# Graph network on one core: the node stage subtracts no row mean in its second residual layer's normalisation and multiplies by gamma in one wide instruction

**Profiler page.** One profiled execution on the slowest core, in us unless ns is written; L12 is line 12 of the kernel. 1 busy time (PEld: TensorE's weight loads), 2 busy tenths in 40 slices (PEclk: granted clock), 3 DMA queues, 4 the chain that ended last, 5 costly groups with the idle time before them and its releaser, 6 DMA issues. The chain is left out here.

```text
span 4230.3 us, 49000 instructions
## 1 busy us (share of the span) xinstructions
PE 2899.9 (69%) x12128; PEld 1933.6 (46%) x12128; DVE 3478.3 (82%) x8156; ACT 2509.0 (59%) x5535; POOL 2568.4 (61%) x2300
## 2 busy tenths in 40 slices
PE   5877777777742788745465455478888885777775
PEld 3555455554530344444455344345555554444443
DVE  4999999999986888668788699677777785788886
ACT  3777777777751666635545444356666564565555
POOL 6666666666501666167577577587666651666664
PEclk9899999999975777667657655677777785655655
DMA  4887766665534888457667566322222221333331
GB/s 117 182 184 192 188 180 193 183 192 188 174 138 122 253 249 254 150 176 245 220 199 242 196 184 198 94 73 69 64 66 66 69 55 38 102 87 91 91 94 49
DMA packets 390823, 624.83 MB, mean 148 GB/s; under 512 B 125015, under 2 KB 206080, under 8 KB 390542
## 3 DMA queue, kind: packets, MB, share of 16 engines
q1 hardware_dynamic: 320782, 508.68, 40.0%
q0 software_dynamic: 69760, 113.02, 11.4%
HBM read 338.14 MB, written 287.17 MB: 148 GB/s over the span
## 5 line engine op out<-in xcount | busy, mean ns | idle before, releaser
L1563 POOL DMA_INDIRECT gs_g<-table_xw,slot_idx x588 | 616.8, 1049 | 319.5 <-issue 261.9
L886 POOL DMA_INDIRECT gs_t<-table_x,slot_idx x392 | 418.4, 1067 | 302.3 <-issue 198.9
L493 POOL DMA_INDIRECT gs<-x,src_idx x200 | 223.9, 1119 | 292.2 <-DMA xd_rows<-gd 211.0
L368 PE MATMUL ps<-ident,gs_g 128*128 128x128 f32 x588 | 143.4, 391 | 369.1 <-DMA gs_g<-table_xw,slot_idx 369.0
L1258 POOL DMA_INDIRECT slot_idx<-node_map,src_idx x200 | 242.1, 1211 | 196.9 <-DMA slot_idx<-node_map,src_idx 103.6
L481 POOL DMA_INDIRECT node_map<-slot_no,end_idx x200 | 302.6, 1513 | 60.9 <-issue 60.0
L1601 ACT ACTIVATE hT_g<-u_g 128x512 f32<-128x512 f32 x147 | 92.4, 629 | 391.5 <-DVE u_g L1662 391.1
L1828 POOL DMA_INDIRECT out<-x_t,end_idx x196 | 205.5, 1049 | 169.4 <-ACT x_t L339 116.7
L368 PEld LDWEIGHTS ps<-ident,gs_g 128*128 128x128 f32 x588 | 95.9, 200 | 408.0 <-issue 344.6
L1655 DVE TENSOR_TENSOR_SCAN agg_g<-same_seg,agg_g,ps 128x512 f32<-128x512 uint8 x147 | 187.8, 1278 | 93.1 <-PE ps L368 92.5
L493 POOL DMA_INDIRECT gd<-x,dst_idx x200 | 218.7, 1093 | 60.9 <-issue 59.7
(11 more groups left out here) (365 smaller groups left out, 9936.3 us busy)
## 6 DMA issues: line engine op xcount, KB each, us to landing
table_xw<-xw_b SPq DMA_DIRECT2D x147, 512.0 KB, 4.6
table_x<-x_b SPq DMA_DIRECT2D x98, 512.0 KB, 2.8
own_g<-table_xw SPq DMA_DIRECT2D x147, 256.0 KB, 4.2
x_in<-x SPq DMA_DIRECT2D x49, 512.0 KB
y_g<-table_x SPq DMA_DIRECT2D x49, 512.0 KB, 4.8
table_xw<-xw_g SPq DMA_DIRECT2D x98, 256.0 KB, 2.8
out<-y_g SPq DMA_DIRECT2D x49, 512.0 KB, 4.2
pen_t<-pen_row SPq DMA_DIRECT2D x98, 256.0 KB, 4.1
```

Of the source, the lines that this page charges most:

```text
L368: last = nc.tensor.transpose(to[0:width, j * P:(j + 1) * P], t[:, j * width:(j + 1) * width], ident[:])
L493: pool.indirect_dma_start(out=to[k % 3][:, j * D:(j + 1) * D], out_offset=None, in_=x, in_offset=bass.IndirectOffsetOnAxis(ap=of[:, n:n + ...
L886: pool.indirect_dma_start(out=self.B[L % RING][g][:, t * D:(t + 1) * D], out_offset=None, in_=table, in_offset=bass.IndirectOffsetOnAxis(a ...
L1563: pool.indirect_dma_start(out=gs[c % 6][:, j * D:(j + 1) * D], out_offset=None, in_=tables[layer], in_offset=bass.IndirectOffsetOnAxis(ap= ...
```

**Old kernel.**

- median of 3 runs: 4228.95 us (4228.57 to 4229.52)
- the profiled execution, its own time: 4232.34 us
- its span: 4230.3 us
- mean granted TensorE clock: 0.738
- node stage, 90 to 1250 us: VectorE busy: 1124.43 of 1160 us
- the same stretch: ScalarE, TensorE, GpSimd busy: 866.12, 875.36, 696.73 us
- the same stretch: granted TensorE clock: 0.90

**Computes.**

```python
def _layernorm(x, axis=-1, eps=1e-05):
    m = jnp.mean(x, axis=axis, keepdims=True)
    v = jnp.var(x, axis=axis, keepdims=True)
    return (x - m) / jnp.sqrt(v + eps)
...
    # _L2_gnn_ref
    out = out.reshape(n, D) @ Wo + bo
    h = out + residual
    mu = h.mean(-1, keepdims=True)
    var = ((h - mu) ** 2).mean(-1, keepdims=True)
    return (h - mu) / jnp.sqrt(var + 1e-05) * gamma + beta
...
x = _layernorm(x + _L0_gnn_ref(...), axis=-1)
x = _layernorm(x + _L1_gnn_ref(...), axis=-1)
x = _layernorm(x + _L2_gnn_ref(...), axis=-1)
x = _layernorm(x + _L3_gnn_ref(...), axis=-1)
```

**Change tried.** Once, in the setup, the mean of `bo` is subtracted from it, which gives `bo_c`. The node stage adds `bo_c` in place of `bo`. Since each row of `x2_b` comes out of a normalisation and has mean zero, each row of `hd_b` then has mean zero too. The eight instructions of 128 columns that subtracted a mean for each row and multiplied by `gamma2` become one `tensor_tensor` of 1024 columns that only multiplies; the eight that follow now wait for that one. The edge stages use `bo` as before.

```diff
+    bo_c = sb("bo_c", [P, D])
...
+        bo_sum = tb("bo_sum", [P, 1])
...
                 v.wait_ge(S("win_ps"), 1)
+                V.tensor_reduce(bo_sum[:], bo[:], AX.X, ALU.add).then_inc(S("bo_sum"), 1)
+                v.wait_ge(S("bo_sum"), 1)
+                V.scalar_tensor_tensor(out=bo_c[:], in0=bo_sum[:, 0:1].to_broadcast([P, D]), scalar=-1.0 / D, in1=bo[:],
+                                       op0=ALU.mult, op1=ALU.add).then_inc(S("bo_c"), 1)
                 V.tensor_copy(b_in_rep[:], b_in[:, 0:1].to_broadcast([P, P])).then_inc(S("b_rep"), 1)
...
-                        V.tensor_tensor(wide_rows(hd_b[q % 2][:]), wide_rows(x2_b[q % 3][:]), row_of_all(bo), ALU.add).then_inc(S("hd"), 1)
+                        V.tensor_tensor(wide_rows(hd_b[q % 2][:]), wide_rows(x2_b[q % 3][:]), row_of_all(bo_c), ALU.add).then_inc(S("hd"), 1)
                         v.wait_ge(S("hd"), q + 1)
                         stats(LND, t, pairs(hd_b[q % 2]), 0, 4, "d_st")
...
                         v.wait_ge(S("w2"), q + 1)
+                        V.tensor_tensor(wide_rows(d_b[:]), wide_rows(hd_b[q % 2][:]), row_of_all(gamma2), ALU.mult).then_inc(S("dg"), 1)
+                        v.wait_ge(S("dg"), q + 1)
                         for k in range(8):
-                            V.scalar_tensor_tensor(out=blocks(d_b)(k), in0=blocks(hd_b[q % 2])(k), scalar=mean[:, LND, k:k + 1],
-                                                   in1=gamma2[:], op0=ALU.subtract, op1=ALU.mult).then_inc(S("dg"), 1)
-                        for k in range(8):
-                            v.wait_ge(S("dg"), 8 * q + k + 1)
                             V.scalar_tensor_tensor(out=blocks(s_b[q % 2])(k), in0=blocks(d_b)(k), scalar=rs[t % 2][:, LND, k:k + 1],
                                                    in1=blocks(s_b[q % 2])(k), op0=ALU.mult, op1=ALU.add).then_inc(S("s"), 1)
```

**Predicted.** The prediction took a loop of nearly always busy VectorE with ScalarE as the node stage's bound. Gains of 13.3 us (full iterations) and 2.5 us (last ones), against 0.7 us of setup, gave net 15 us: 4214 us, range 4202 to 4221.

**Outcome.** The edit hardly moved the run time (-0.3%).

| | before | after |
|---|---|---|
| median | 4228.61 us (20 runs) | 4216.27 us (20 runs) |
| ratio after to before | | 0.997, 95% interval 0.9962 to 0.9978 |
| span of the profiled execution | 4230.3 us | 4215.1 us |
| node stage from 90 us on, VectorE busy | 1124.43 of 1160 us | 1092.53 of 1160 us |
| start of the first instruction behind the node stage (the memset of `one`) | 1285.70 us | 1274.50 us |

One of the twenty runs before took 8674.53 us; the ratio is that of the other runs, which agree closely. The last two rows are one trace each and work out to 11.2 us gained up to the end of the node stage and 4.0 us behind it, where the change touches nothing.

A forecast was written before the change was run, and what follows sets the result against it.

The forecast's parts named there:

- VectorE's saving: Node stage: eight narrow instructions (2.09 us) become one wide product (1.26 us), 0.83 us less per iteration, 41 us over 49.
- Most of it is lost to a wait for ScalarE: Node stage: VectorE reaches the next iteration's wide addition early and finds ScalarE's copy of xw2 not there.
- How much is left of it: Node stage: 0.31 us of the 0.83 collected per full iteration, about 43 iterations, 13.3 us.
- a loop of VectorE and ScalarE: Node stage: VectorE's last small root result releases ScalarE's h1T; VectorE's next wide addition needs ScalarE's xw2 copy; leaves 0.31 us.
- The last iterations and the setup: End of node stage: perhaps the full 0.83 us three times, 2.5 us gained; setup's reduction and centred bias add perhaps 0.7 us.
- The term of the ordinary iterations: Node stage: about 43 full iterations times 0.31 us saved, 13.3 us.

**Why the prediction was right in its total, and where a term of it was not.**

The change took 0.85 us of work off VectorE in each of 49 iterations of the node stage, about 41 us, and the kernel got 12.3 us faster (4228.61 to 4216.27 us, ratio 0.997, interval 0.9962 to 0.9978). The forecast was 4214 us. So little came through because two closed loops of waits that do not run through the saved work stand close below the old period of 24.03 us: one of ScalarE and TensorE at 23.89 us, which sets the new period, and one of VectorE and ScalarE at 23.72 us. The forecast had the second of them and not the first.

- **VectorE's saving.** Expected: eight narrow instructions of 2.09 us replaced by a wide one of 1.26. Measured: 1.24. Right. The Trainium skill, "VectorE: DVE Perf Modes", section "Rules for kernel authors", advises to minimise the number of operations rather than the semaphores; this trace agrees for eight operations that became one with a wait of its own. But the eight started 0.26 us apart (2.09 / 8) though each lasts 0.34, so the price of many is read from starts, not from durations.
- **Most of it is lost to a wait for ScalarE.** Expected: VectorE arrives early at the addition that needs ScalarE's copy of xw2, a product of TensorE's, and waits. Right, this is where the saved time goes, though it is not what sets the length of the period: that wait grew from 1.4 us in total to 25.7 us between 200 and 1250 us, in 42 iterations. With the wide product left out, a further 1.24 us an iteration off VectorE, the kernel came to 4208.5 us and not to 4155, and the wait grew to 74.0 us between 200 and 1150 us.
- **How much is left of it.** Expected: 0.31 us in each full iteration, 13.3 us, from a loop of VectorE and ScalarE that was taken to be the only other limit. This term was mis-sized: an ordinary iteration fell from 24.03 to 23.89 us, 0.14 us. A second loop held it, ScalarE to TensorE and back: ScalarE's xdT copy, the two products of the scores, the z and x1T copies, the turn of x_in, the xT copy. (The products make the attention scores; to turn is to transpose.) It takes 23.89 us when TensorE does the two products at a granted clock of 0.54 (1.86 and 1.79 us, 3.45 us from start to end) and by estimate some 1.6 us less at 1.00 (1.02 us each, 1.88 us from start to end). With VectorE's order altered so that the addition no longer waited for the copy of xw2, the period stayed 23.89; with six idle matmuls ahead of the products, which then ran at a clock of 1.00, it fell to 23.72, 0.31 below 24.03 as the forecast had it; with both it fell to 23.25, the end of the stage came 38.8 us earlier than before the change, and the kernel took 4183.27 us against 4222.5 before on the same chip (ratio 0.9913, 0.9891 to 0.9935).
- **Why this wasn't seen.** The prediction read one iteration closely, one in which the products ran at full rate. In 19 of 44 iterations before the change they were slow, without cost, since VectorE needed more than 23.89 us anyway; after it in 43 of 44. The forecast asked which loop comes next after VectorE's, and found one of two.
- **The last iterations and the setup.** Expected: 2.5 us gained, 0.7 lost. In the traces, from the last ordinary iteration to the end of the stage 3.5 us were gained (108.96 us before, 105.51 after). The first `nm`, VectorE's last small instruction of an iteration, came at 29.16 us before and 30.09 after, but at 29.45 to 29.50 in five other kernels with the same setup and at 30.49 in a sixth; so the setup's cost is some 0.3 us and the rest varies with the run. Right in size.
- **That the total came out near the forecast is luck.** The term of the ordinary iterations came to 43 times 0.14, 6.0 us, and not to 13.3; other gains, which the forecast did not have or had smaller, filled up part of it. In the traces 11.2 us are from the node stage: 6.8 in the 39 iterations compared, of which 39 times 0.14 make 5.5 and a few longer iterations of the kernel before the rest, 0.9 ahead of them and 3.5 behind. The rest of the traces' difference, 4.0 us, lies in the edge stages that weren't changed, whose length in eight traces with the same code there went from 2928.5 to 2944.6 us. So it is no effect that can be put down to the change.

On the clock: in the iterations shown here TensorE stood idle for 3.23 us before the slow products and for 1.58 or 1.75 us, or 0.58 us behind the idle matmuls, before the fast ones, but with the wide product left out one slow product came after only 2.02 us, and the kernel before has slow ones after 1.13 us, at 398.51 and 903.94 us, where the turn of x_in ahead of that wait was slow already (1.06 us in place of 0.60). There the clock had fallen earlier. The Trainium skill, "TensorE: Matmul & The Clock Gate", section "HAM oscillation — how this bites in real kernels", tells of kernels in which a wait in each tile throttles TensorE anew so that each tile's work starts at the low clock. By that rule the slow products are a thing of the loop's own idle time, and the runs with idle matmuls ahead of the products agree: 1.86 us became 1.02. But an iteration has a second long wait, of 2.33 to 2.97 us, ahead of the turn of gT, and the slow stretch can stand there instead: this turn took over 0.8 us, in place of 0.66, in 17 of 42 iterations before the change, in none of 42 after it, and in 18 of 42 with the six idle matmuls, whose granted clock from 240 to 1140 us was 0.94 against 0.93 without them. So they moved the slow stretch to where no loop was held up by it, more than they raised the clock. Which arrangement of work and waits tips an iteration one way or the other was not settled by these runs.

**What to carry to other kernels.**

When work is taken off the busiest engine of a software pipeline, look for every closed loop of waits that doesn't run through that work, write down its length, and expect the longest of them as the new period; here there were two within some 0.3 us of the old period, and only loosening both let the saving through. Read more than one iteration for this: a loop that is sometimes slow is hidden while the busy engine is slower still. A filler that is to have certain products run at TensorE's full clock must end before they could start: sixteen idle matmuls, 3.74 us, ended 1.9 us too late and gave back what six, 1.50 us where they ran at the full clock, won. It need not raise the clock on the whole; it is enough that the slow stretch falls where nothing waits for it.

**What the runs showed of the hardware that was not expected.**

The same two products took 1.02 us each or 1.86 and 1.79 us in the same kernel, by TensorE's granted clock (1.00 and 0.54), and the slow stretch moved about within the iteration. In the kernel before, one iteration had it from the turns of gT and gd on (granted clock 0.60 from 320.7 to 324.6 us, and the period was no longer for it) and a later one in the products. The idle matmuls, of 128 columns in fp32, showed as two each in the trace (sixteen written, 32 counted, 3.74 us together), while the four transposes of a turn showed as four. A single trace of the edge stages, with the code unchanged, differed by up to 16 us from another.
